# Attention rows normalised after the product with v, with reciprocals spread by transfers, and all q and k tiles finished by ACT and DVE

### What does this kernel compute?

```python
def layer(x, mask, Wq, Wk, Wv, Wo, bo):          # x: 256 x 256
    q, k, v = heads(x @ Wq), heads(x @ Wk), heads(x @ Wv)
    sim = where(mask, q @ k.T * 64 ** -0.5, very_negative)
    return merge(softmax(sim, axis=-1) @ v) @ Wo + bo

x = layernorm(x + layer(x, adj, Wq, Wk, Wv, Wo, bo))
h = layernorm(x) * gamma + beta
x = layernorm(x + layer(h, adj | eye, wq1, wk1, wv1, w_out1, b_out))
```

### What was edited?

The planes are now made of the exponentials times 2^15, both halves of a head's rows in one operation. The reciprocals of the row sums are taken once for a pair, written to DRAM (`nout`) and read back so that each partition of a head holds all its 256 reciprocals (`nin`). DVE multiplies the product with v by them (`ot`), ACT rounds that to the high half, and POOL takes the low half. No tile of q or k is copied for POOL any more. The scale of v's columns is undone in the rows of the output weights. The order of all lists, the banks and the setup of the weights are new, and the deepest lag grows from five to six steps.

```diff
-    ("raw", 1, 2, -2),                      # and ("raw", 1, 3, -3) of ACT_ORDER
-    ("proj_hi", 1, 2, -3), ("proj_lo", 1, 2, -3), ... ("proj_hi", 1, 3, -3),   # POOL_ORDER
+    ("mask", 1, -2), ("diag", -3), ("bias", 1, -5), ("v2", 0, 2, -2), ("ot_lo", 1, 0, -5), ("v3", 0, 2, -2),
+    ("ot_lo", 1, 1, -5), ("ot_lo", 1, 2, -5), ("ot_lo", 1, 3, -5), ("rstd", 1, -6), ("out", -6),
...
+            def rows_out(layer, pair, g):
+                sp.wait_ge(recip_done[layer], pair_count(layer, g, pair))
+                if g:
+                    sp.wait_ge(norms_done[layer][pair], 32 * g)
+                sp.dma_start(rows[layer][pair].rearrange("a c p -> p (a c)"),
+                             rsums[layer][pair][:].rearrange("p a c -> p (a c)"),
+                             allow_slow_non_contiguous=True).then_inc(rows_done[layer][pair], 16)
+
+            def norms_in(layer, pair, g):
+                sp.wait_ge(rows_done[layer][pair], 16 * (g + 1))
+                if before := earlier(layer, g, pair, 2):
+                    sp.wait_ge(ot_done[layer], pair_count(layer, *before))
+                for hh in range(2):
+                    sp.dma_start(norms[layer][pair % 2][hh * HEAD:(hh + 1) * HEAD, :],
+                                 rows[layer][pair][hh:hh + 1].rearrange("a c p -> a (c p)").broadcast_to([HEAD, NODES])
+                                 ).then_inc(norms_done[layer][pair], 16)
...
             def first_plane(layer, pair, hh, g):
-                act.wait_ge(scale_done[layer], head_count(layer, g, pair, hh))
+                act.wait_ge(exp_done[layer], head_count(layer, g, pair, hh))
...
-                for ic in range(CH):
-                    a = nc.scalar.activation(planes[layer][pair % 2][:, hh, ic, 0, :],
-                                             e_bank(layer, pair, hh)[:, ic * NODES:(ic + 1) * NODES], ACT.Copy,
-                                             scale=scales[layer][pair][:, hh, ic:ic + 1])
-                a.then_inc(p1_done[layer], 1)
+                nc.scalar.activation(planes[layer][pair % 2][:, hh, :, 0, :],
+                                     e_bank(layer, pair, hh)[:].rearrange("p (c j) -> p c j", c=CH), ACT.Copy,
+                                     scale=PLANE).then_inc(p1_done[layer], 1)
...
-                nc.scalar.activation(ot_hi[layer][:, pair, :], bank_of("pv", layer, pair)[:, 0:NODES], ACT.Copy,
-                                     scale=v_back[:, pair:pair + 1] if layer else 1.0 / PLANE).then_inc(ot_hi_done[layer], 1)
+                nc.scalar.activation(ot_hi[layer][:, pair, :], ot[layer][pair][:],
+                                     ACT.Copy).then_inc(ot_hi_done[layer], 1)
...
-            def plane_scale(layer, pair, hh, g):
-                dve.wait_ge(recip_done[layer], head_count(layer, g, pair, hh))
-                nc.vector.tensor_scalar(scales[layer][pair][:, hh, :], rsums[layer][pair][:, hh, :], PLANE, None,
-                                        ALU.mult).then_inc(scale_done[layer], 1)
+            def reciprocals(layer, pair, g):
+                dve.wait_ge(exp_done[layer], head_count(layer, g, pair, 1))
+                if g:
+                    dve.wait_ge(rows_done[layer][pair], 16 * g)
+                nc.vector.reciprocal(rsums[layer][pair][:], sums[layer][pair][:]).then_inc(recip_done[layer], 1)
...
-                for ic in range(CH):
-                    o = nc.vector.scalar_tensor_tensor(
-                        planes[layer][i][:, hh, ic, 1, :], e_bank(layer, pair, hh)[:, ic * NODES:(ic + 1) * NODES],
-                        scales[layer][pair][:, hh, ic:ic + 1], planes[layer][i][:, hh, ic, 0, :], ALU.mult, ALU.subtract)
-                o.then_inc(p2_done[layer], 1)
...
+                    planes[layer][i][:, hh, :, 1, :], e_bank(layer, pair, hh)[:].rearrange("p (c j) -> p c j", c=CH),
+                    PLANE, planes[layer][i][:, hh, :, 0, :], ALU.mult, ALU.subtract).then_inc(p2_done[layer], 1)
...
+            def attended(layer, pair, g):
+                dve.wait_ge(pv_done[layer], pair_count(layer, g, pair))
+                dve.wait_ge(norms_done[layer][pair], 32 * (g + 1))
...
+                    ot[layer][pair][:], bank_of("pv", layer, pair)[:, 0:NODES], 1.0 / PLANE,
+                    norms[layer][pair % 2][:], ALU.mult, ALU.mult).then_inc(ot_done[layer], 1)
...
+            def attended_lo(layer, pair, g):
+                pool.wait_ge(ot_hi_done[layer], pair_count(layer, g, pair))
+                nc.gpsimd.tensor_tensor(ot_lo[layer][:, pair, :], ot[layer][pair][:], ot_hi[layer][:, pair, :].bitcast(f32),
+                                        ALU.subtract).then_inc(ot_lo_done[layer], 1)
```

More of the change, by code:

```diff
@@ L26 @@
 PE_ORDER = (
[L27 to L31, removed]
+    ("xt", -1), ("proj", 1, 1, -3), ("proj", 1, 0, -3), ("proj", 1, 3, -3), ("proj", 1, 2, -3),
@@ L32 @@
+    ("scores", 1, 0, -3), ("pv", 1, 0, -4), ("pv", 1, 1, -4), ("pv", 0, 0, -2), ("scores", 1, 1, -3), ("wo", 1, -5),
+    ("pv", 0, 1, -2), ("pv", 1, 2, -4), ("scores", 1, 2, -3), ("proj", 0, 1, -1), ("wo", 0, -2), ("proj", 0, 0, -1),
+    ("scores", 1, 3, -3), ("proj", 1, 5, -3), ("proj", 0, 2, -1), ("scores", 0, 0, -1), ("ht", -2),
+    ("proj", 1, 4, -3), ("pv", 1, 3, -4), ("scores", 0, 1, -1),
 )
 ACT_ORDER = (
-    ("p1", 0, 1, 0, -2), ("xt_hi", -1), ("exp", 0, 1, 1, -2), ("exp", 1, 3, 1, -4), ("p1", 0, 1, 1, -2),
@@ L41 @@
-    ("exp", 0, 0, 0, -1), ("proj_hi", 0, 2, -1), ("exp", 0, 0, 1, -1), ("p1", 0, 0, 0, -1), ("p1", 0, 0, 1, -1),
-    ("exp", 1, 3, 0, -3), ("proj_hi", 1, 1, -2), ("exp", 0, 1, 0, -1), ("proj_hi", 1, 0, -2), ("p1", 1, 3, 0, -3),
-    ("raw", 1, 2, -2),
+    ("ot_hi", 1, 1, -5), ("proj_hi", 1, 4, -4), ("p1", 0, 0, 1, -2), ("exp", 0, 1, 0, -2), ("proj_hi", 1, 1, -3),
+    ("p1", 0, 1, 0, -2), ("proj_hi", 1, 0, -3), ("ot_hi", 1, 2, -5), ("exp", 0, 1, 1, -2), ("proj_hi", 1, 3, -3),
+    ("ot_hi", 1, 3, -5), ("p1", 0, 1, 1, -2), ("xt_hi", -1), ("exp", 1, 3, 0, -4), ("exp", 1, 3, 1, -4),
@@ new lines @@
+    ("p1", 1, 3, 0, -4), ("proj_hi", 1, 2, -3), ("p1", 1, 3, 1, -4), ("exp", 1, 0, 0, -3), ("p1", 1, 0, 0, -3),
+    ("ot_hi", 0, 0, -2), ("exp", 1, 0, 1, -3), ("p1", 1, 0, 1, -3), ("ot_hi", 0, 1, -2), ("exp", 1, 1, 0, -3),
+    ("p1", 1, 1, 0, -3), ("proj_hi", 0, 1, -1), ("exp", 1, 1, 1, -3), ("p1", 1, 1, 1, -3), ("proj_hi", 0, 0, -1),
+    ("exp", 1, 2, 0, -3), ("exp", 1, 2, 1, -3), ("proj_hi", 1, 5, -3), ("p1", 1, 2, 0, -3), ("proj_hi", 0, 2, -1),
+    ("p1", 1, 2, 1, -3), ("ot_hi", 1, 0, -4), ("ht_f", -2), ("exp", 0, 0, 0, -1), ("p1", 0, 0, 0, -1),
@@ L44 @@
+    ("exp", 0, 0, 1, -1),
 )
 DVE_ORDER = (
[L47 to L60, removed]
+    ("max", 0, 1, 0, -2), ("recip", 0, 0, -2), ("ot", 1, 3, -5), ("max", 0, 1, 1, -2), ("proj_lo", 1, 4, -4),
@@ new lines @@
+    ("p2", 0, 0, 1, -2), ("proj_lo", 1, 1, -3), ("stats", 1, -6), ("proj_lo", 1, 0, -3), ("p2", 0, 1, 0, -2),
+    ("recip", 0, 1, -2), ("proj_lo", 1, 3, -3), ("p2", 0, 1, 1, -2), ("aggr", 1, -6), ("xt_lo", -1),
+    ("max", 1, 0, 0, -3), ("max", 1, 0, 1, -3), ("ot", 1, 0, -4), ("p2", 1, 3, 0, -4), ("recip", 1, 3, -4),
+    ("proj_lo", 1, 2, -3), ("ot", 0, 0, -2), ("p2", 1, 3, 1, -4), ("max", 1, 1, 0, -3), ("max", 1, 1, 1, -3),
+    ("ot", 1, 1, -4), ("p2", 1, 0, 0, -3), ("y", 1, -5), ("ot", 0, 1, -2), ("p2", 1, 0, 1, -3),
@@ L61 @@
+    ("max", 1, 2, 0, -3), ("max", 1, 2, 1, -3), ("p2", 1, 1, 0, -3), ("proj_lo", 0, 1, -1), ("y", 0, -2),
+    ("recip", 1, 0, -3), ("stats", 0, -2), ("aggr", 0, -2), ("p2", 1, 1, 1, -3), ("max", 1, 3, 0, -3),
+    ("ot", 1, 2, -4), ("recip", 1, 1, -3), ("max", 1, 3, 1, -3), ("proj_lo", 0, 0, -1), ("recip", 1, 2, -3),
+    ("proj_lo", 1, 5, -3), ("max", 0, 0, 0, -1), ("p2", 1, 2, 0, -3), ("p2", 1, 2, 1, -3), ("max", 0, 0, 1, -1),
+    ("proj_lo", 0, 2, -1), ("p2", 0, 0, 0, -1),
 )
 POOL_ORDER = (
-    ("proj_hi", 1, 2, -3), ("proj_lo", 1, 2, -3), ("v3", 0, 2, -2), ("mask", 1, -2), ("proj_hi", 1, 3, -3),
@@ L65 @@
-    ("proj_lo", 1, 3, -3), ("x1", -3), ("rstd", 1, -5), ("bias", 1, -4), ("mask", 0, -1), ("out", -5),
-    ("rstd", 0, -2), ("h", -2), ("bias", 0, -1), ("diag", -2), ("h_hi", -2), ("h_lo", -2), ("v2", 0, 2, -1),
+    ("mask", 1, -2), ("diag", -3), ("bias", 1, -5), ("v2", 0, 2, -2), ("ot_lo", 1, 0, -5), ("v3", 0, 2, -2),
+    ("ot_lo", 1, 1, -5), ("ot_lo", 1, 2, -5), ("ot_lo", 1, 3, -5), ("rstd", 1, -6), ("out", -6),
+    ("ot_lo", 0, 0, -2), ("bias", 0, -2), ("ot_lo", 0, 1, -2), ("mask", 0, -1), ("x1", -3), ("rstd", 0, -2),
@@ L67 @@
+    ("h", -2), ("h_hi", -2), ("h_lo", -2),
 )
 SP_ORDER = (
[L70 to L73, removed]
+    ("nout", 0, 0, -2), ("turn", 1, 1, 1, -4), ("turn", 0, 0, 0, -2), ("nin", 1, 1, -4), ("nout", 1, 2, -4),
@@ L74 @@
+    ("turn", 0, 0, 1, -2), ("turn", 0, 1, 0, -2), ("nin", 0, 0, -2), ("nout", 0, 1, -2), ("turn", 0, 1, 1, -2),
+    ("turn", 1, 2, 0, -4), ("turn", 1, 2, 1, -4), ("nin", 0, 1, -2), ("nout", 1, 3, -4), ("turn", 1, 3, 0, -4),
```

(121 more changed lines are left out.)

22 lines of the change are left out of this document (6 added, 16 removed).

### Where does the old version spend its time?

One profiled execution on the slowest core, in us unless ns is written; L12 is line 12 of the kernel. 1 busy time (PEld: TensorE's weight loads), 2 busy tenths in 40 slices (PEclk: granted clock), 3 DMA queues, 4 the chain that ended last, 5 costly groups with the idle time before them and its releaser, 6 DMA issues.

```text
span 1055.3 us, 31014 instructions
## 1 busy us (share of the span) xinstructions
PE 979.6 (93%) x9606; PEld 864.8 (82%) x9606; DVE 998.5 (95%) x3862; ACT 943.9 (89%) x2889; POOL 577.6 (55%) x904
## 2 busy tenths in 40 slices
PE   4499999999999999999999999999999999999874
PEld 3488888888888888888888888888888888888764
DVE  6589999999999999999999999999999999999973
ACT  3489999999999999999999999999999999999972
POOL 1245555665555666555556655555665555566532
PEclk9699999999999999999999999999999999999997
DMA  5346676776767677666667866676686776667643
GB/s 154 53 73 109 117 123 119 121 141 122 114 124 124 122 121 139 113 121 120 128 116 123 141 119 119 121 126 117 121 140 123 115 127 120 119 121 130 118 92 71
DMA packets 435043, 124.99 MB, mean 118 GB/s; under 512 B 415936, under 2 KB 434112, under 8 KB 434880
## 3 DMA queue, kind: packets, MB, share of 16 engines
q1 hardware_dynamic: 434880, 123.00, 65.4%
HBM read 13.90 MB, written 8.39 MB: 21 GB/s over the span
## 4 chain that ended last, share of the span: by engine, by line
DVE 61%; PE 15%; ACT 14%; issue 9%; DMA 1%; POOL 0%; ACTq 0%; SPq 0%; DVEq 0%; POOLq 0%
DVE probs L646 17%; DVE planes L666 17%; ACT planes L525 6%; DVE ot_lo L673 5%; ACT bank L514 5%; PE bank L337 4%; DVE scales L659 3%; DVE v L621 3%; PE bank L339 3%; PE bank L338 3%; PE bank L378 3%; PE bank L354 2%; DVE rsums L654 2%; DVE x_in L682 2%; DVE xt_lo L611 2%
## 5 line engine op out<-in xcount | busy, mean ns | idle before, releaser
L514 ACT ACTIVATE bank<-probs,negmax 128x256 f32<-128x256 f32 x768 | 367.5, 482 | 16.9 <-DVE negmax L646 13.0
L525 ACT ACTIVATE planes<-bank,scales 128x256 f16<-128x256 f32 x768 | 320.4, 476 | 41.7 <-DVE scales L659 39.4
L666 DVE SCALAR_TENSOR_TENSOR planes<-bank,scales,planes 128x256 f16<-128x256 f32 x768 | 330.3, 474 | 7.3 <-ACT planes L525 4.4
L646 DVE CUSTOM_DVE_ANT_0 probs<-bank,mask 128x256 f32<-128x256 f32 x768 | 287.2, 413 | 6.0 <-PE bank L354 5.7
L378 PE MATMUL bank<-turned,v 128*64 128x256 f16 x2816 | 180.3, 276 | 15.2 <-issue 10.5
L378 PEld LDWEIGHTS bank<-turned,v 128*64 128x64 f16 (+1 forms) x2816 | 146.6, 110 | 37.0 <-issue 25.8
L514 ACT ACTIVATION_READ_ACCUMULATOR bank<-probs,negmax 128x1 f32 x768 | 154.0, 201 | 0.0
L354 PE MATMUL bank<-k_hi,q_hi 64*128 64x256 f32 x768 | 131.3, 328 | 16.4 <-DVE negmax L646 9.5
L337 PE MATMUL bank<-xt_hi,w_hi_k 128*128 128x256 f32 x384 | 115.8, 302 | 10.6 <-DVE xt_lo L611 10.6
L337 PE MATMUL bank<-w_hi_o,ot_hi 128*128 128x256 f32 x384 | 116.0, 302 | 9.7 <-DVE ot_lo L673 7.1
L354 PEld LDWEIGHTS bank<-k_hi,q_hi 64*128 64x128 f32 x768 | 77.5, 185 | 57.6 <-issue 47.8
(11 more groups left out here) (98 smaller groups left out, 2685.0 us busy)
## 6 DMA issues: line engine op xcount, KB each, us to landing
x_in<-in_x SPq DMA_DIRECT2D x32, 256.0 KB, 3.1
out<-x SPq DMA_DIRECT2D x32, 256.0 KB, 2.3
turned<-planes SPq DMA_TRANSPOSE x384, 3.3
adj_in<-in_adj SPq DMA_DIRECT2D x32, 64.0 KB, 2.6
probs<-in_L_gnn_w_qkv SPq DMA_DIRECT2D x2, 512.0 KB, 7.8
turned<-in_L_gnn_w_qkv SPq DMA_DIRECT2D x1, 512.0 KB, 4.6
turned<-in_L_gnn_w_out SPq DMA_DIRECT2D x1, 512.0 KB, 9.1
probs<-in_L_gnn_Wq SPq DMA_DIRECT2D x1, 256.0 KB, 3.2
```

What stands on the lines that cost most here:

```text
L514: e = nc.scalar.activation(e_bank(layer, pair, hh)[:, ic * NODES:(ic + 1) * NODES], probs[layer][pair % 2][:, hh, ic, :], ACT.Exp, bias=ne ...
L525: a = nc.scalar.activation(planes[layer][pair % 2][:, hh, ic, 0, :], e_bank(layer, pair, hh)[:, ic * NODES:(ic + 1) * NODES], ACT.Copy, sc ...
L646: m = nc.vector.tensor_tensor_reduce(out=probs[layer][pair % 2][:, hh, ic, :], in0=s_ps[hh][:, ic * NODES:(ic + 1) * NODES], in1=mask[laye ...
L666: o = nc.vector.scalar_tensor_tensor(planes[layer][i][:, hh, ic, 1, :], e_bank(layer, pair, hh)[:, ic * NODES:(ic + 1) * NODES], scales[la ...
```

### What were the times without the change?

| | |
|---|---|
| time, median of 3 (us) | 1059.64 (1057.72 to 1068.8) |
| profiled execution: time, span (us) | 1057.38, 1055.3 |
| PE busy | 979.6 (93%), 9606 instructions |
| DVE busy | 998.5 (95%), 3862 instructions |
| ACT busy | 943.9 (89%), 2889 instructions |
| POOL busy | 577.6 (55%), 904 instructions |
| transfers: packets, share of 16 engines | 434880, 65.4% |
| chain that ended last: DVE, PE, ACT | 61%, 15%, 14% |

### What did the forecast say?

PE was taken to bound the kernel, its packed matmul stretches unable to shrink: 29.9 us a graph, 957 us, plus 65 us for a pipeline one step deeper gave 1022 us, between 1000 and 1046.

### Did it help?

The kernel now needs 121.1% more time.

The change more than doubled the time: 2345.71 us (median of 4, 2342.02 to 2356.59) against 1059.69 us, a ratio of 2.211 (95% interval 2.198 to 2.224). No engine that computes is full any more; the transfers are.

A forecast was written before the change was run, and what follows sets the result against it.

The forecast's parts named there:

- the transfer term: New transfers of the reciprocals: no term in the 1022 us; only the slower case priced them, at 1135 us.
- The sum of 1022 us: Whole kernel: 957 us at 29.9 us a graph, plus 65 us for a pipeline one step deeper.
- strongest other side: Transfers: if 4-byte packets cost twice or more, queue and issue order set 33.5 us a graph, 1135 us; slower 0.10.
- The sum of the engines: Per graph: DVE falls to about 26.3 us, ACT to about 26.7, PE's work stays; a graph takes 29.9 us.
- DVE's terms: On DVE: 91.6 us scale operations and about 28 us reciprocals go, planes 330 to 261, subtractions add 44; some 145 less.
- filling and draining: Start and end of the pipeline: some 60 us before the change, 65 us with a pipeline one step deeper.

### Why was the prediction wrong?

**The main cause.** Each pair's 512 reciprocals are stored to DRAM as 512 packets of 4 bytes that lie side by side in one stretch of 2 KB, and such packets, in flight together, hold up all transfers. Added alone to the old kernel, with nothing waiting for them, these 192 stores took it from 1060.96 to 1849.46 us, 4.1 us a store; the records of all transfers grew by 1800 us of the 16 engines, 293 ns for each small packet. With the change in place, moving the same packets 512 bytes apart took it from 2346 to 1230 us, and cutting each store to one packet took it to 1176 us. What in the chip makes neighbouring small packets so slow is not shown.

**What the slow stores do.** They and the transfers of planes run on the same transfer engines, and it is the packets of planes that get long: 84 ns each in place of 24, where the mean record of a 4-byte packet is 14 ns. So a transfer of planes lands in 13.3 us in place of 3.3. ACT cannot overwrite a planes buffer until then, and waits 1204 us in sum. SP waits another 521 us for stores to land before it issues their reads.

**The step that failed: the size of the transfer term.** The sum of 1022 us had no term for the new transfers at all. The prediction had them only as its strongest other side, at a chance of about one in ten, with packets that cost "twice or more" of the present ones: 33.5 us a graph, 1135 us. The packets of the kernel before took 690 us x 16 / 434880 = 25 ns each; each new one added 293 ns, more than eleven times that, most of it to the packets of planes. 3072 of them a graph are 56 us of all 16 engines on top of the 21.6 that the old transfers need; the records overlap, and the measured pace was 71.3 us. Nothing in the trace of before had a store of 4-byte packets into adjacent places of DRAM, and the prediction priced one by packets of another kind.

**Is it the smallness of the packets?** Not by itself. The table takes the engines' 784 us with one-packet stores as the base and lays what is above it on the stores' packets, whichever packets' records it is in. The change's row holds the dearer reads too, and the second and third rows the first graph's six stores side by side, so 16 and 14 ns are upper bounds.

| store of a pair | engines busy | added for one packet | kernel |
|---|---|---|---|
| 512 of 4 bytes, side by side (the change) | 2502 us | (2502 - 784) x 16 / 98304 = 280 ns | 2346 us |
| 512 of 4 bytes, 512 bytes apart | 880 us | 96 x 16 / 95232 = 16 ns at most | 1230 us |
| 512 of 4 bytes, into SBUF | 866 us | 82 x 16 / 95232 = 14 ns at most | 1266 us |
| 128 of 16 bytes, side by side | 834 us | 50 x 16 / 23808 = 34 ns | 1258 us |

The Trainium skill, "DMA: Bandwidth & Descriptors", Specifications, puts the smallest transfer at line rate at 512 bytes and says that below it "SDMA does read-modify-write". All four rows lie far below that size, but the trace agrees only for the first: 4-byte packets 512 bytes apart add at most 16 ns each. That many rewrites of the same few bytes have to wait for one another would fit the rows, and is not shown. How near two packets must lie was not tried either. The same page, Rules for kernel authors, says that a strided last dimension becomes one descriptor for each element and should be made contiguous. This case agrees: 98304 packets for 192 stores, and with 16 bytes in one piece 1258 us.

**The second omission: the reads and SP's order.** With the store down to one packet the kernel still took 1176 us, 119 more than with stores and reads for the first graph alone (1057 us). The prediction gave the reads no term. Two reads a pair are 12 x 0.59 = 7.1 us of issue time a graph on the one queue that also issues the transfers of planes, and a graph took 34.6 us in place of 29.7. How the loss divides between the issue of the reads, their data and the wait for the round trip was not taken apart. Among the slow stores the reads are dearer still: cut to one partition of a head, they took the kernel from 2346 to 2012 us.

**The sum of the engines: pace right, total wrong.** Without the later graphs' transfers the new arithmetic ran at 29.7 us a graph, forecast 29.9, and PE set it, busy 99.6% of the middle stretch. DVE's terms were right by rows, whose sum fell by 151 us (1211.9 to 1061.1) where 145 were forecast, but its busy time fell by only 97 (998.5 to 901.1). The rows of DVE before add up to 1211.9 us for 998.5 busy, since operations overlap the ones behind them, so deleting 91.6 us of them frees less. As PE was the limit, that cost nothing. What did cost was filling and draining, forecast at 65 us: 32 graphs at 29.7 us are 950 of the span of 1055 us, which leaves 105. In its first 200 us this kernel fell 1.04 of a graph behind the old one, some 31 us, and it ended at 1056.84 us against 1060.96, no gain that single executions show. So, with the later transfers away, the forecast of 1022 us was still 35 us too low; how much of that is the first graph's own transfers and how much the new lists is open.

### What carries over to other kernels?

A change that sends a small vector across partitions through DRAM is priced by its packets and by where they land, not by its bytes. Try the store by itself in the old kernel, and keep each partition's values in one piece, or the elements far apart, if they must pass DRAM. When the pacing transfers and the new ones share engines and one issuing queue, a slow new one stops work that never asks for its result. And an engine freed by 100 us is worth only its distance to the next full engine, less what the new pipeline costs in its start.

### What did the runs show of the hardware that was not expected?

A store of 512 packets of 4 bytes to adjacent places of DRAM, 2 KB in all, cost the old kernel 4.1 us of its time; each such packet added 293 ns to the records of all transfers. With each packet 512 bytes from the next it added at most 16 ns. In one and the same run the first kind of store landed in 9.4 us and the second in 2.3. Into SBUF, 8 bytes apart, a packet added at most 14 ns, and 16-byte packets side by side in DRAM added 34 ns. The records of 4-byte packets themselves stay short, a mean of 14 ns with the change and 30 ns with the stores alone in the old kernel. The time shows on the bystanders: the mean of the 256-byte packets was 24 ns before, 84 and 83 ns in these two kernels, and 26 ns with the elements apart. How near two packets must lie to slow each other was not tried beyond 4 and 512 bytes.
